# Cross attention of a decoder layer: row scores in seven blocks of 128 queries, maxima and reciprocals moved by transfers

## What was changed

Row scores take 128 queries in each matmul, so 7 blocks x 3 instead of 8 x 3. A key transpose takes two blocks of 64 columns at once, six in place of twelve; the keys then stand on 128 partitions in two banks, and ScalarE copies each half of the partitions to both halves of `b_khi`. The maxima are transposed at once to seven rows of 128, which ScalarE negates into `b_mrow`, and seven transfers lay them into the row of `b_q`. The transpose of the maxima is issued earlier, between the key scores of step 4, and the row scores lie in steps 1 to 3. The reciprocals are spread over the partitions by eight transfers in place of matmuls, and the multiplication by them comes one sequence later.

```diff
         def maxima_to_row(nb, nj):           # sync engine, new
+            sp.wait_ge(b_row.sem, b_row.at(nb + 1))
+            for i in range(QT):
+                sp.dma_start(b_q[MROW:MROW + 1, nj, 128 * i:128 * i + 128].bitcast(F32), b_mrow[i:i + 1, :].bitcast(F32)).then_inc(b_rld.sem, 16)
+        def spread(b):
+            sp.wait_ge(b_rcp.sem, b_rcp.at(b + 1))
+            for g in range(2):
+                for e in range(2):
+                    for half in range(2):
+                        sp.dma_start(b_rrep[64 * g + 32 * half:64 * g + 32 * half + 32, QUART * e:QUART * e + QUART],
+                                     b_rec[64 * g + 32 * e:64 * g + 32 * e + 32, :]).then_inc(b_spr.sem, 16)
...
         def keys_rest(b, j):                 # VectorE
-            for r in range(3):
+            for r in range(2):
+                dve.wait_ge(b_ktev.sem, b_ktev.at(2 * b + r + 1))
+                for par in range(2):
...
-            for k in range(24):
+            for k in range(ROWS):
...
+                keys_rest(b + 1, 1 - j)
+                outputs(b - 2)
+                maxima(b + 1, 1 - j)
+                reciprocals(b - 1)
...
         def keys_out(nb, nj, r):             # ScalarE
-            for e in range(2):
-                ins = copy(b_khi[64 * e:64 * e + 64, nj, 4 * KP * r:4 * KP * r + 4 * KP], ps[0:DC, r, 0:4 * KP])
+            for par in range(2):
+                for e in range(2):
+                    dst = b_khi[64 * e:64 * e + 64, nj, 6 * KP * r:6 * KP * r + 6 * KP].rearrange(
+                        "p (m two k) -> p two m k", two=2, k=KP)
+                    ins = copy(dst[:, par, :, :], ps[64 * par:64 * par + 64, r, 0:3 * KP].rearrange("p (m k) -> p m k", k=KP))
...
+                exps(b, 2 * u + 1)
+                if u == 4 and nb is not None:
                     rows_out(nb, nj)
-                exps(b, 2 * u + 1)
...
         def key_transposes(nb, nj):          # TensorE
-            for r in range(3):
-                for q in range(4):
+            for r in range(2):
+                for q in range(3):
...
         def row_scores(nb, nj, ks):
                 if i == 0:
-                    pe.wait_ge(b_klev.sem, b_klev.at(3 * nb + r + 1))
+                    pe.wait_ge(b_klev.sem, b_klev.at(4 * nb + (2 if r == 0 else 4)))
...
         def maxima_rows(nb, nj):
-            for r in range(2):
-                for q in range(4):
-                    ins = mm(ps[0:1, 1 + r, TILE * q:TILE * q + TILE], b_mx[:, nj, 4 * r + q:4 * r + q + 1],
-                             ident[0:TILE, 0:TILE], start=True, stop=True)
+            nc.tensor.transpose(ps[0:QT, 2, 0:128], b_mx[:, nj, :], ident[:]).then_inc(b_rmm.sem, 1)
...
         def sequence(b, j, nb, first=False):
-                ks = [] if nb is None or u == 0 else list(range(7 * u - 7, min(7 * u, 24)))
+                ks = list(range(7 * u - 7, 7 * u)) if nb is not None and 1 <= u <= 3 else []
                 if u == 0:
-                    pe.wait_ge(b_row.sem, b_row.at(2 * (b + 1)))
+                    pe.wait_ge(b_rld.sem, b_rld.at(16 * QT * (b + 1)))
                 key_scores(b, j, 2 * u, (nb, 1 - j, ks[0:2]))
                 if u == 0 and nb is not None:
                     key_transposes(nb, 1 - j)
+                if u == 4 and nb is not None:
+                    maxima_rows(nb, 1 - j)
                 key_scores(b, j, 2 * u + 1, (nb, 1 - j, ks[2:4]))
...
-                if u == 4 and nb is not None:
-                    maxima_rows(nb, 1 - j)
-                if u == 5 and not first:
-                    spread(b - 1)
```

More of the change, by code:

```diff
@@ L37 @@
 QUART = NQ // 4
+QT = NQ // 128
+ROWS = 3 * QT
 INTER = 704
@@ L106, in build @@
     xn = sb("xn", [TILE, 2, D])
+    stats_base = cursor[0]
     ln_stats = sb("ln_stats", [TILE, NT, 6])
@@ L184, in build @@
     b_khi = sb("b_khi", [128, 2, KC * KP], F32R)
-    b_mx3 = sb("b_mx3", [TILE, 2, H // 2, 3])
-    b_mx = sb("b_mx", [TILE, 2, H // 2])
-    b_sel = sb("b_sel", [128, 2, 128])
+    b_mx3 = sb("b_mx3", [128, 2, QT, 3])
+    b_mx = sb("b_mx", [128, 2, QT])
+    b_rrep = sb("b_rrep", [128, CHUNK])
+    cursor[0] = xn_base
     b_ones = sb("b_ones", [KP, 32])
-    cursor[0] = xn_base
     b_ds = sb("b_ds", [128, QUART])
     b_rec = sb("b_rec", [128, QUART])
+    assert cursor[0] <= stats_base
+    cursor[0] = stats_base
+    b_mrow = sb("b_mrow", [QT, 128], F32R)
     cursor[0] = phase_base + 4 * (H // 2) * T
@@ L310, in build @@
     b_two, b_den, b_dev = sig("b_two"), sig("b_den"), sig("b_dev")
-    b_rcp, b_spr, b_nrm = sig("b_rcp"), sig("b_spr"), sig("b_nrm", 2)
+    b_rcp, b_spr, b_nrm, b_rld = sig("b_rcp"), sig("b_spr"), sig("b_nrm"), sig("b_rld")
     f_gu, f_sl, f_hr = sig("f_gu"), sig("f_sl", 2), sig("f_hr", 2)
@@ L408, in load_kv, with keys_next, maxima_to_row @@
             sp.dma_start(b_kv[:, j, :, :], a["ctx"][b].rearrange("(p c) d -> p c d", c=KC)).then_inc(b_ld[j].sem, 16)
+        def keys_next(b, j):
+            sp.wait_ge(b_kvc.sem, b_kvc.at(b + 1))
+            sp.wait_ge(b_rmm.sem, b_rmm.at((ROWS + 3) * b + 2))
+            load_kv(b + 2, j)
+        def maxima_to_row(nb, nj):
+            sp.wait_ge(b_row.sem, b_row.at(nb + 1))
[8 more added lines that the diff above has]
+                                     b_rec[64 * g + 32 * e:64 * g + 32 * e + 32, :]).then_inc(b_spr.sem, 16)
         load_kv(0, 0)
         load_kv(1, 1)
-        with sp.Fori(0, NSEQ // 2 - 1) as i:
+        maxima_to_row(0, 0)
+        keys_next(0, 0)
+        maxima_to_row(1, 1)
+        with sp.Fori(0, NSEQ // 2 - 2) as i:
             for j in range(2):
[L414 to L417, removed]
+                b = 2 * i + j + 1
+                keys_next(b, 1 - j)
+                maxima_to_row(b + 1, j)
+                spread(b - 1)
+        keys_next(NSEQ - 3, 1)
+        maxima_to_row(NSEQ - 2, 0)
+        spread(NSEQ - 4)
+        maxima_to_row(NSEQ - 1, 1)
+        for b in range(NSEQ - 3, NSEQ):
+            spread(b)
         sp.wait_ge(b_pv.sem, b_pv.at(NSEQ * STEPS))
@@ L655, in keys_rest, with reciprocals, outputs @@
         def keys_rest(b, j):
-            for r in range(3):
[L657 to L660, removed]
+            for r in range(2):
+                dve.wait_ge(b_ktev.sem, b_ktev.at(2 * b + r + 1))
+                for par in range(2):
+                    lo, hi = (t[64 * rows:64 * rows + 64, j, 6 * KP * r:6 * KP * r + 6 * KP].rearrange(
+                        "p (m two k) -> p two m k", two=2, k=KP)[:, par, :, :] for t, rows in ((b_klo, 0), (b_khi, par)))
+                    v.tensor_tensor(lo, ps[64 * par:64 * par + 64, r, 0:3 * KP].rearrange("p (m k) -> p m k", k=KP),
+                                    hi.bitcast(F32), ALU.subtract).then_inc(b_klev.sem, 1)
         def maxima(b, j):
-            for k in range(24):
-                dve.wait_ge(b_rmm.sem, b_rmm.at(29 * b + 3 + k + 1))
-                v.tensor_reduce(b_mx3[:, j, k // 3, k % 3:k % 3 + 1], ps[0:TILE, k % 3, 0:4 * KP], AX.X, ALU.max
+            for k in range(ROWS):
+                dve.wait_ge(b_rmm.sem, b_rmm.at((ROWS + 3) * b + 2 + k + 1))
+                v.tensor_reduce(b_mx3[:, j, k // 3, k % 3:k % 3 + 1], ps[:, k % 3, 0:4 * KP], AX.X, ALU.max
                                 ).then_inc(b_mxd.sem, 1)
-            dve.wait_ge(b_mxd.sem, b_mxd.at(24 * (b + 1)))
+            dve.wait_ge(b_mxd.sem, b_mxd.at(ROWS * (b + 1)))
             v.tensor_reduce(b_mx[:, j, :], b_mx3[:, j, :, :], AX.X, ALU.max).then_inc(b_mxc.sem, 1)
-        def outputs(b):
+        def reciprocals(b):
             dve.wait_ge(b_dev.sem, b_dev.at(b + 1))
             v.reciprocal(b_rec[:], b_ds[:]).then_inc(b_rcp.sem, 1)
-            dve.wait_ge(b_spr.sem, b_spr.at(b + 1))
+        def outputs(b):
+            dve.wait_ge(b_spr.sem, b_spr.at(128 * (b + 1)))
             mine = q_ctx[:, :, bass.ds(S * b, S)]
-            v.tensor_tensor(mine, mine, ps[:, 0, 0:CHUNK].rearrange("p (i s) -> p i s", s=S), ALU.mult
-                            ).then_inc(b_nrm.sem, 1)
+            v.tensor_tensor(mine, mine, b_rrep[:].rearrange("p (i s) -> p i s", s=S), ALU.mult).then_inc(b_nrm.sem, 1)
         keys_rest(0, 0)
@@ L683, in _ @@
         maxima(1, 1)
-        with dve.Fori(0, NSEQ // 2 - 1) as i:
+        keys_rest(2, 0)
+        maxima(2, 0)
+        reciprocals(0)
+        with dve.Fori(0, NSEQ // 2 - 2) as i:
             for j in range(2):
[L686 to L691, removed]
+                b = 2 * i + j + 2
+                keys_rest(b + 1, 1 - j)
+                outputs(b - 2)
+                maxima(b + 1, 1 - j)
+                reciprocals(b - 1)
+        keys_rest(NSEQ - 1, 1)
+        outputs(NSEQ - 4)
+        maxima(NSEQ - 1, 1)
+        for b in range(NSEQ - 3, NSEQ):
+            reciprocals(b)
+            outputs(b)
         with dve.Fori(0, NT // 2) as i:
@@ L971, in keys_out @@
                 act.wait_ge(b_st.sem, b_st.at(2 * KC * (nb - 1)))
```

(53 more changed lines are left out.)

## The computation

```python
S, H, LK, DC = 56, 16, 1500, 64       # KP x KC = 125 x 12 keys
for b in range(32):
    scores = q[b] @ rope(ctx[b]).T    # 896 x 1500
    p = softmax(scores, axis=-1)
    out[b] = p @ ctx_kept[b]          # 896 x 64, then an output projection
```

## The kernel as it stood

| what | before |
|---|---|
| median of three runs | 2939.71 us (2936.46 to 2942.05) |
| the profiled execution's own time | 2928.26 us |
| its span in the profile | 2926.4 us |
| TensorE matmul busy, whole span | 2624.7 us (90%) |
| granted TensorE clock, 1000 to 1300 us | 1.00 |
| busy in those 300 us: TensorE matmul, VectorE, ScalarE, GpSimd | 299.44, 165.81, 156.29, 183.24 us |

### Profiler output for the unedited kernel

One profiled execution on the slowest core, in us unless ns is written; L12 is line 12 of the kernel. 1 busy time (PEld: TensorE's weight loads), 2 busy tenths in 40 slices (PEclk: granted clock), 3 DMA queues, 4 the chain that ended last, 5 costly groups with the idle time before them and its releaser, 6 DMA issues. The chain is left out here.

```text
span 2926.4 us, 54489 instructions
## 1 busy us (share of the span) xinstructions
PE 2624.7 (90%) x17640; PEld 1761.8 (60%) x17640; DVE 1688.8 (58%) x2614; ACT 1238.2 (42%) x2354; POOL 1434.0 (49%) x1203
## 2 busy tenths in 40 slices
PE   4257999899999999999999999899988859999997
PEld 1013666555555555555555564577756648888887
DVE  3997666555555555555555322366645466666665
ACT  3112111245555555555555411244334436666654
POOL 0452555545666665666665400144435346665664
PEclk8567999889999999999999999999979879999998
DMA  2352000000000000000000010000000026555554
GB/s 70 85 151 55 26 25 25 24 9 11 10 12 14 10 10 10 10 12 14 10 10 11 15 51 0 2 1 0 0 2 0 9 77 168 153 169 150 166 161 134
DMA packets 88650, 137.19 MB, mean 47 GB/s; under 512 B 14789, under 2 KB 63285, under 8 KB 88598
## 3 DMA queue, kind: packets, MB, share of 16 engines
q1 hardware_dynamic: 88598, 136.49, 16.6%
HBM read 134.14 MB, written 2.31 MB: 47 GB/s over the span
## 5 line engine op out<-in xcount | busy, mean ns | idle before, releaser
L990 ACT ACTIVATE b_pt<-ps 125x448 f32<-125x448 f32 x768 | 399.9, 545 | 515.3 <-PE ps L1549 493.0
L1253 POOL TENSOR_TENSOR b_sum<-b_pt 125x448 f32<-125x448 f32 x384 | 431.2, 1143 | 266.6 <-PE ps L1574 245.5
L665 DVE TENSOR_REDUCE b_mx<-ps 112x1 f32<-112x500 f32 x768 | 460.7, 668 | 147.0 <-PE ps L1529 147.0
L1565 PE MATMUL ps<-b_pt,b_kvr 125*64 125x448 f32 x1536 | 331.0, 552 | 0.4 <-ACT q_ctx L878 0.4
L1547 PE MATMUL ps<-q_all,b_khi 128*125 (+1 forms) x768 | 300.2, 391 | 0.6 <-ACT b_q L980 0.6
L1529 PE MATMUL ps<-b_khi,b_q 96*112 96x500 f32 x768 | 291.9, 424 | 2.8 <-DVE b_klo L659 2.8
L1549 PE MATMUL ps<-b_q,b_klo 128*125 128x448 f32 x768 | 281.4, 366 | 0.0
L1359 POOL TENSOR_TENSOR e_gulo<-e_wgu,e_guhi 128x512 fp32r<-128x512 f32 x136 | 191.9, 1412 | 171.5 <-ACT e_guhi L878 169.9
L1835 PE MATMUL ps<-e_xhi,e_guhi 128*128 (+1 forms) x544 | 201.3, 370 | 10.4 <-issue 10.4
L1835 PE MATMUL ps<-e_xhi,e_gulo 128*128 (+1 forms) x544 | 201.0, 369 | 0.0
L1835 PE MATMUL ps<-e_xlo,e_guhi 128*128 (+1 forms) x544 | 200.4, 368 | 0.0
(11 more groups left out here) (243 smaller groups left out, 5177.4 us busy)
## 6 DMA issues: line engine op xcount, KB each, us to landing
e_wgu<-in_W_exp SPq DMA_DIRECT2D x136, 256.0 KB, 2.7
e_tw<-route_rows SPq DMA_DIRECT2D x136, 224.0 KB, 3.4
e_wd<-in_W_exp SPq DMA_DIRECT2D x136, 128.0 KB, 2.5
b_kv<-in_ctx SPq DMA_DIRECT2D x32, 375.0 KB
m_bb<-bc_rows SPq DMA_DIRECT2D x16, 672.0 KB, 6.6
m_cc<-bc_rows SPq DMA_DIRECT2D x16, 672.0 KB, 4.6
a_wq<-in_Wq SPq DMA_DIRECT2D x16, 128.0 KB, 2.1
a_wo<-in_Wo_T SPq DMA_DIRECT2D x16, 128.0 KB, 2.1
```

The costliest lines, as they stand in the source:

```text
L665: v.tensor_reduce(b_mx3[:, j, k // 3, k % 3:k % 3 + 1], ps[0:TILE, k % 3, 0:4 * KP], AX.X, ALU.max).then_inc(b_mxd.sem, 1)
L990: nc.scalar.activation(b_pt[:, c % 4, CHUNK * g:CHUNK * g + CHUNK], ps[0:KP, 3 + (2 * c + g) % 3, 0:CHUNK], ACT.Exp).then_inc(b_exp.sem, 1)
L1253: ins = p.tensor_tensor(b_sum[:, half], b_pt[:, 2 * u % 4, half], b_pt[:, 2 * u % 4 + 1, half], ALU.add)
L1565: ins = mm(ps[64 * g:64 * g + 64, 6, 0:CHUNK], b_kvr[:, c, :], b_pt[:, c % 4, CHUNK * g:CHUNK * g + CHUNK], start=c == 0, stop=c == KC - 1 ...
```

## A guess before measuring

TensorE sets the pace: about 3.3 us saved per sequence, mostly returned by two waits, leaves 0.4 us (13 us in all), plus some vanished row-score waits, less a few us for end transfers: 2922 us, range 2885 to 2960.

## Timing with the edit

The kernel needs nearly the same time, 0.46% more.

The kernel became slower: 2952.03 us, the median of five runs (2951.45 to 2957.12), against 2939.71 us; the ratio is 1.0046, 95% interval 1.003 to 1.0062. I had forecast 2922 us.

The account below looks back on a forecast made before the run.

Parts of the forecast that it names:

- two waits: In each sequence TensorE waits about 1.7 us for both key halves at the second row score, 1.2 us at the maxima transpose.
- The work taken off TensorE: Per sequence: reciprocal matmuls 0.68 us, half the key transposes 0.60, three row scores 0.63, maxima matmuls 1.62; about 3.3 us.
- half of the transposes: Key transposes on TensorE: half of their 1.21 us, 0.60 us, saved in each sequence.
- A copy of 375 columns: ScalarE's key eviction: 0.49 us per copy instead of 0.59, eight copies in place of six.
- a remainder: VectorE's part of the key eviction: four instead of three, about 0.56 us each.
- The balance: Per sequence, about 3.3 us saved on TensorE, most given back by two new waits; about 0.4 us stays.
- waits of row scores: In each sequence some of TensorE's row-score waits vanish (0.29 us), added to the gain.
- about 0.4 us of each sequence stays, 13 us in all: The net gain on TensorE after both new waits, over 32 sequences.
- The way that was named for a slower outcome: Seven maxima transfers land after TensorE's last step, delaying the next sequence 1 us each time: about 2960 us; slower 0.28.
- a few us for transfers at the two ends: Transfers at the two ends: a few us taken off the forecast gain.

## Looking back

### Why the prediction was wrong: two waits were counted at the full clock

The main cause of the loss is one new wait, and what it does to the clock. Each sequence's second row score needs the second half of the keys, and it has to wait 2.05 us for eight ScalarE copies and four VectorE remainders. In 15 of the last 28 sequences the granted clock then falls to half for about 3.5 us, which costs 1.60 us each time (34.81 against 33.21 us). With eight idle matmuls (their result is overwritten unread) put into that wait, and nothing else changed, the clock held and the kernel took 2925.82 us instead of 2952.03: 26 us, more than the 12 us of the loss. With the key transposes alone put back to twelve in three groups, wait and fall both went, and the kernel took 2895.85 us, 1.5% less than before the change.

Point by point:

- **The work taken off TensorE was judged nearly right.** The prediction took about 3.3 us off each sequence: reciprocal matmuls, three of 24 row scores, sixteen maxima matmuls, half of the transposes. In a sequence with the full clock the weight loads were busy 16.50 us, against 19.36 before: 2.86 us less. The transposes were mis-sized: six of them, with 128 columns, take 0.78 us, not half of 1.21 us.
- **The two waits were judged right in place, and a little short in size.** The forecast was about 1.7 us for the keys (measured 2.05) and 1.2 us for the maxima (1.26). By the forecast's own figures (keys ready at 1011.5, the row score's load due 0.6 us ahead of 1010.25) the first is 1.85 us, so part of the shortfall is a slip of arithmetic. A copy of 375 columns took 0.478 us (forecast 0.49) and a remainder 0.546 us (0.56).
- **The balance held where the clock held.** The forecast kept 0.4 us of each sequence and let some waits of row scores vanish; a sequence with the full clock took 33.21 us against 33.78 before, 0.57 us less. The row-score waits hardly shrank, from 0.87 to 0.78 us in such a sequence. The kernel with the wait filled took 2925.82 us, near the predicted 2922.
- **The step that failed is the sum "about 0.4 us of each sequence stays, 13 us in all".** It took a wait to cost its own length, and put what the clock loses behind it at nothing, without a reason. Before the change the granted clock was 1.00 from the third interval of the loop on, and TensorE's weight loads never stood idle there for more than 0.7 us at a time; with 2 us of idle time it fell in about half of the sequences. In the last 28 sequences 28 x 0.5 us = 14 us were gained (33.26 us with the full clock, on average, against 33.77 before) and 15 x 1.60 us = 24 us lost; with 3 us more in the first three intervals that is about the loss of 12.
- **The way that was named for a slower outcome did not happen.** That was the seven small transfers landing late, 1 us in each sequence, put at about 2960 us (32 x 1 us on the predicted 2922 is 2954). In the steady loop they cost 0.2 us, and nothing once the maxima were transposed one pair of key scores later (2926.17 us): they are issued some 5.6 us before the next sequence needs the row. Ahead of the loop's first sequence, with little to hide them, TensorE's weight loads stood idle for 6.18 us until the row had landed; the forecast had allowed a few us for transfers at the two ends. So the chance of 0.28 for a slower kernel was given for another reason than the one that came true.

The size of a fall can be read from the rows: a mean clock of 0.95 over 34.81 us, with levels 1.0 and 0.5, is about 3.5 us at half speed, hence about 1.7 us lost; 1.60 us was measured. The Trainium skill, in "TensorE: Matmul & The Clock Gate", section "HAM oscillation — how this bites in real kernels", reckons the loss in the same way, as half of the throttled time, and describes a loop in which a wait for transfers, longer than the one here and repeated in every pass, makes the clock fall in every pass. This case's trace agrees on the price, 1.60 us measured against about 1.7, but here the clock fell in only about half of the passes.

What stays open: why the clock falls in some sequences and not in others. The length of the wait does not tell them apart: after the change it was 1.99 to 2.07 us where the clock fell and 1.98 to 2.06 us where it held. With the transpose of the maxima one pair of key scores later the waits were 1.99 to 2.09 us with a fall, 2.00 to 2.08 us without. For instance, the wait of 2.05 us at 1021.17 has a fall behind it and this one, in the next sequence, has none:

```profile
1055.91 0.19 PEld L1568 LDWEIGHTS ps<-b_khi,b_q 96*128 96x128 f32 x1 [1.98 <-DVE b_klo L696]
```

### What to carry to other kernels

Where one engine is almost without gaps, price a new wait on it twice: by its length, and by what the clock may lose behind it; look at the granted clock before and after by windows of one pass of the loop. When fewer and larger instructions replace more and smaller ones, see when the first consumer can start: here 0.4 us saved on the transposes made the second consumer wait for the last of them, at 2.05 us. Small transfers in place of matmuls were nearly free in the steady loop (0.2 us in a sequence) because they were issued early and awaited late.

### What the runs showed of the hardware that was not expected

- Matmuls whose result nobody reads made the kernel faster: eight in each sequence, 1.76 us of weight loads in a wait that would have been idle, gave 26 us.
- Behind a wait of about 2 us the granted clock fell, in 15 of 28 sequences after the change and in 20 of 28 where the transpose of the maxima had been moved later; behind a wait of 1.25 us (for the maxima, with the wait for the keys filled or removed) it did not fall in any of 28 sequences.
- Seven transfers of 512 bytes took 4.31 us to issue, 0.6 us each, and one took 1.6 us from issue to landing. The eight transfers of 28 KB that spread the reciprocals took 5.02 us, also 0.6 us each, and 1.8 us to landing. The page of the kernel after has the landings:

```profile
b_rrep<-b_rec SPq DMA_DIRECT2D x256, 28.0 KB, 1.8
b_q<-b_mrow SPq DMA_DIRECT2D x224, 0.5 KB, 1.6
```

The issue of seven is longer than the landing of one: for these sizes the number of transfers, far more than their size, sets the time.
